# Down stage of a two-layer transformer block: another order on each engine, two integer buffers, four query stores a batch, scale maxima by TensorE

## What was changed

The maxima: the row maxima are spread on a diagonal (identity times the maximum of each partition), a matmul with a matrix of ones puts them on every partition, and VectorE reduces them. In the up stage the zeroing of the padded part of `h` is split, the larger part after the first integers. In the down stage the integers of batch b >= 1 go to the space of batch b-1 in `h`; ACT, VectorE and TensorE have another order; the scratch for queries has another layout and is stored with four transfers a batch of 128 partitions (8 heads) each; `b_o` is added by GpSimd at the start of the heads stage.

```diff
-    def on_pool(pool):
-        pool.wait_ge(top_done, 1)
-        nc.gpsimd.partition_all_reduce(top_all, top, P, REDUCE_MAX).then_inc(all_done, 1)
+        chain.link(nc.vector.tensor_reduce(top, m["row_max"][:, col, 0:B], AX_X, ALU.max))
+        nc.vector.tensor_scalar(diag, m["ident"][:, :], top, None, ALU.mult).then_inc(diag_done, 1)
...
+        dve.wait_ge(all_full, 1)
+        chain.link(nc.vector.tensor_reduce(top_all, bank, AX_X, ALU.max))
+    def on_pe(pe):
+        pe.wait_ge(diag_done, 1)
+        nc.tensor.matmul(bank, ones, diag, start=True, stop=True).then_inc(all_full, 1)
...
 # up stage, GpSimd
-            nc.gpsimd.memset(h[I_LAST:P, IC - 1, :], 0.0).then_inc(pad_done, 1)
+            nc.gpsimd.memset(ones[:, :], 1.0).then_inc(ones_done, 1)
+            pool.wait_ge(ones_done, 1)
+            nc.gpsimd.memset(h[I_LAST:P, IC - 1, 0:S], 0.0).then_inc(pad_done, 1)
             pool.wait_ge(pad_done, 1)
+            pool.wait_ge(int_done, 1)
+            nc.gpsimd.memset(h[I_LAST:P, IC - 1, S:], 0.0).then_inc(pad_done, 1)
...
 # down stage
+    def h_int(b):
+        if b == 0:
+            return m["gate_up"][:, :].rearrange("p (k s) -> p k s", k=IC)
+        return h[:, :, (b - 1) * S:(b - 1) * S + S // 2].bitcast(BF16)
-                    for g in range(2):
-                        for part in range(2):
-                            sp.dma_start(m["q_scr"][b:b + 1, 2 * c + g, part].rearrange("o d h s -> (o h) d s"),
-                                         q1(b, part, c)[64 * g:64 * g + 64].bitcast(F32)).then_inc(q1_out[b % 2], 16)
+                    for part in range(2):
+                        sp.dma_start(m["q_scr"][b, part, :, NH // KC * c:NH // KC * (c + 1)].rearrange("d h s -> h d s"),
+                                     q1(b, part, c).bitcast(F32)).then_inc(q1_out[b % 2], 16)
 # ACT: integers(b) no longer waits for down_full; the order of a step i
+            rounding(1)
             integers(0)
-            rounding(1)
             for i in range(B + 2):
+                if i + 2 < B:
+                    rounding(i + 2)
+                if i + 1 < B:
+                    integers(i + 1)
                 if i >= 2:
                     q_high(i - 2)
-                if i + 1 < B:
-                    integers(i + 1)
-                if i + 2 < B:
-                    rounding(i + 2)
                 if 1 <= i <= B:
                     x_high(i - 1)
 # VectorE
                 if i < B:
                     scale_down(i)
-                if 1 <= i <= B:
-                    normalise(i - 1)
                 if i >= 2:
                     q_low(i - 2)
+                if 1 <= i <= B:
+                    x_low(i - 1)
                 if i < B:
                     statistics(i)
-                if 1 <= i <= B:
-                    x_low(i - 1)
                 if i + 2 < B:
                     clip(i + 2)
+                if i < B:
+                    normalise(i)
 # GpSimd
-                    nc.gpsimd.tensor_tensor(xs(i - 1), xs(i - 1), bo, ALU.add).then_inc(s["x_biased"], 1)
 # TensorE
-            for i in range(B + 1):
-                if i >= 1:
+            for i in range(B + 2):
+                if i >= 2:
+                    project(i - 2)
+                if 1 <= i <= B:
                     turn(i - 1)
                 if i + 1 < B:
                     down(i + 1)
-                if i >= 1:
-                    project(i - 1)
 # heads stage
-                q = m["q_scr"][bass.ds(b, 1), g].rearrange("o a d h s -> (o a d) (h s)")
+                q = m["q_scr"][bass.ds(b, 1), :, :, GH * g:GH * g + GH].rearrange("o a d h s -> (o a d) (h s)")
+            pool.wait_ge(s["bo_in"], 16)
+            for b in range(B):
+                nc.gpsimd.tensor_tensor(x[:, b * ST:(b + 1) * ST, :], x[:, b * ST:(b + 1) * ST, :],
+                                        bo_row[:, :].unsqueeze(1).broadcast_to([P, ST, D]), ALU.add)\
+                    .then_inc(s["x_biased"], 1)
```

More of the change, by code:

```diff
@@ L122, in build @@
         m["pairs"] = [banks[:, n:n + 2, :] for n in range(0, 8, 2)]
-        m["q_scr"] = nc.dram_tensor("q_scratch", (B, NG, 2, DH, GH, S), F32).ap()
+        m["q_scr"] = nc.dram_tensor("q_scratch", (B, 2, DH, NH, S), F32).ap()
         m["k_scr"] = nc.dram_tensor("k_scratch", (B, NG, 2, DH, GH, S), F32).ap()
@@ L775, with quant_scale @@
 WO1, WF, UF, WI, UI, WC, UC, WXO, UCO = range(9)
-def quant_scale(m, sb, which):
+def quant_scale(m, sb, which, ones, diag):
     nc, A, sem = m["nc"], m["A"], m["sem"]
-    exp_done, top_done, all_done = (sem(f"{which}_{k}") for k in ("exp_done", "top_done", "all_done"))
+    exp_done, diag_done, all_full = (sem(f"{which}_{k}") for k in ("exp_done", "diag_done", "all_full"))
     work = sb(f"{which}_work", [P, 8])
@@ L785, in quant_scale @@
     col = 0 if which == "x_scale" else 1
+    bank = m["psum"][7][:, 0:P]
     def on_act(act):
@@ L790, in on_dve @@
     def on_dve(dve, chain, between=None):
-        nc.vector.tensor_reduce(top, m["row_max"][:, col, 0:B], AX_X, ALU.max).then_inc(top_done, 1)
+        chain.link(nc.vector.tensor_reduce(top, m["row_max"][:, col, 0:B], AX_X, ALU.max))
+        nc.vector.tensor_scalar(diag, m["ident"][:, :], top, None, ALU.mult).then_inc(diag_done, 1)
         if between:
@@ L796, in on_dve @@
         chain.link(nc.vector.reciprocal(sig, one_e))
-        dve.wait_ge(all_done, 1)
+        dve.wait_ge(all_full, 1)
+        chain.link(nc.vector.tensor_reduce(top_all, bank, AX_X, ALU.max))
         chain.link(nc.vector.tensor_tensor(part, sig, top_all, ALU.mult))
@@ L800, in on_dve @@
         chain.link(nc.vector.reciprocal(m["scales"][:, col, 1:2], m["scales"][:, col, 0:1]))
-    def on_pool(pool):
-        pool.wait_ge(top_done, 1)
-        nc.gpsimd.partition_all_reduce(top_all, top, P, REDUCE_MAX).then_inc(all_done, 1)
-        pool.wait_ge(all_done, 1)
-    return on_act, on_dve, on_pool
+    def on_pe(pe):
+        pe.wait_ge(diag_done, 1)
+        nc.tensor.matmul(bank, ones, diag, start=True, stop=True).then_inc(all_full, 1)
+    return on_act, on_dve, on_pe
 def ffn_up(m, sb):
@@ L822, in ffn_up @@
     up_sx = sb("up_sx", [P, IC])
-    on_act, on_dve, on_pool = quant_scale(m, sb, "x_scale")
+    ones, diag_x = sb("ones", [P, P]), sb("diag_x", [P, P])
+    on_act, on_dve, on_pe = quant_scale(m, sb, "x_scale", ones[:, :], diag_x[:, :])
     scale_ready, ratio_done, clip_done, int_done = (sem(f"up_{k}") for k in ("scale_ready", "ratio_done", "clip_done",
@@ L828, in ffn_up @@
     raw_in, raw_hi, raw_lo, chain_s, pad_done = (sem(f"up_{k}") for k in ("raw_in", "raw_hi", "raw_lo", "chain", "pad_done"))
+    ones_done = sem("up_ones_done")
     passed = {k: sem(f"up_passed_{k}") for k in ("sp", "act", "dve")}
@@ L941, in _ @@
             quantise(0)
-            dve.wait_ge(pad_done, 1)
+            dve.wait_ge(pad_done, 2)
             with dve.Fori(0, B - 1) as b:
@@ L948, in _ @@
         def _(pool):
-            on_pool(pool)
-            nc.gpsimd.memset(h[I_LAST:P, IC - 1, :], 0.0).then_inc(pad_done, 1)
+            nc.gpsimd.memset(ones[:, :], 1.0).then_inc(ones_done, 1)
+            pool.wait_ge(ones_done, 1)
+            nc.gpsimd.memset(h[I_LAST:P, IC - 1, 0:S], 0.0).then_inc(pad_done, 1)
             pool.wait_ge(pad_done, 1)
+            pool.wait_ge(int_done, 1)
+            nc.gpsimd.memset(h[I_LAST:P, IC - 1, S:], 0.0).then_inc(pad_done, 1)
+            pool.wait_ge(pad_done, 2)
             def cut(n):
@@ L995, in batch @@
                         transposes(b + 1)
+            pe.wait_ge(ones_done, 1)
+            on_pe(pe)
             transposes(0)
@@ L1012, in ffn_down @@
     nc, A, sem, x, h, psum = m["nc"], m["A"], m["sem"], m["x"], m["h"], m["psum"]
-    h_int = m["gate_up"][:, :].rearrange("p (k s) -> p k s", k=IC)
     scaled = sb("scaled", [P, ST, D])
@@ L1020, in ffn_down @@
     ones = sb("ones", [P, P])
-    bo_row = sb("bo_row", [P, D])
     round_c = sb("round_c", [P, 2])
@@ L1024, in ffn_down @@
     stats, mv, rs, var_eps = sb("stats", [P, ST, 6]), sb("mv", [P, ST, 2]), sb("rs", [P, ST]), sb("var_eps", [P, ST])
-    on_act, on_dve, on_pool = quant_scale(m, sb, "h_scale")
+    on_act, on_dve, on_pe = quant_scale(m, sb, "h_scale", ones[:, :], xn[:, 0, 0:P])
     names = ("scale_ready", "diag_done", "row_full", "row_done", "rounded", "clipped", "h_ready", "down_full",
              "scaled_done", "x_new", "ln_done", "rs_done", "xn_done", "xt_full", "xt_hi", "xt_lo", "q_full", "q_hi", "q_lo",
-             "x_biased", "chain", "pool", "bo_in", "ones_done")
+             "chain", "pool", "ones_done", "ones_of_pool")
     s = {k: sem(f"down_{k}") for k in names}
@@ L1046, in _ @@
         def _(sp):
-            sp.dma_start(bo_row[:, :], A["L1_xattn_b_o"].partition_broadcast(P)).then_inc(s["bo_in"], 16)
             for b in range(B):
@@ L1050, in _ @@
                     sp.wait_ge(s["q_lo"], KC * b + c + 1)
-                    for g in range(2):
```

(49 more changed lines are left out.)

## The program it belongs to

```python
x = x + L0_xattn(layernorm(x), ctx, ctx, mask, ...)          # x: 8 batches, 512 tokens, 256 channels
x = x + L0_ffn(layernorm(x), clip_x, clip_down, w_gate, w_up, w_down)
x = x + L1_xattn(layernorm(x), ctx, ctx, ..., b_o)           # 16 heads of 16 channels
x = x + L1_ffn(layernorm(x), ...)                            # a scan over the 8 batches

# L0_ffn: one scale for the whole activation tensor, twice
def act_fake_quant(v, clip):
    scale = sigmoid(clip) * max(abs(v)) / 127
    return clip(round(v / scale), -128, 127) * scale
xq = act_fake_quant(x, clip_x)
h  = act_fake_quant(silu(xq @ gate.T) * (xq @ up.T), clip_down)   # 704 channels
return h @ weight_fake_quant(w_down).T
# start of L1_xattn
Q = layernorm(x) @ W_q.T + b_q ;  ...  ;  return attn @ W_o.T + b_o
```

## The kernel as it stood

| what | value |
|---|---|
| median of 3 runs | 1268.26 us (1265.88 to 1269.09) |
| the profiled execution | 1266.7 us, span 1264.9 us |
| busy over the span | PE 81%, DVE 69%, ACT 54%, POOL 21% |
| up stage's scale, 303.0 to 316.0 us | PE idle all 13 us |
| down stage | 390.5 to 529.3 us |
| 433 to 480 us (four batches) | PE busy 33.33, DVE 41.18, ACT 32.07, POOL 23.50 us; PE clock 0.93 |
| 500 to 530 us | PE busy 5.59, DVE 3.82 us; DMA share 0.24, 93 GB/s |
| first fortieth of the span | 201 GB/s |
| heads, 600 to 1200 us | PE busy 582.58 of 600 us |

### Its profile

How to read it: one execution, slowest core, us unless ns; L and a number is a source line. 1 busy time by engine, 2 the same in 40 slices (tenths; PEclk the granted TensorE clock), 3 DMA queues, 4 the chain that set the end, 5 groups by cost and what they waited for, 6 DMA issues and landing times. The chain is left out here.

```text
span 1264.9 us, 19412 instructions
## 1 busy us (share of the span) xinstructions
PE 1022.2 (81%) x5497; PEld 672.8 (53%) x5504; DVE 878.5 (69%) x1698; ACT 682.7 (54%) x1150; POOL 259.7 (21%) x290
## 2 busy tenths in 40 slices
PE   1899999990773667058999999999999999999880
PEld 0688877880321445023446656566566665665560
DVE  5578888886795797166786686766867668675326
ACT  4455555552784673005656665666656666556422
POOL 3114444452230554230000010000100001000013
PEclk9999999995896788558999999999999999999985
DMA  6533333320100022222222222222222122210007
GB/s 201 189 106 106 105 105 105 105 88 9 33 28 10 18 87 93 98 82 80 81 76 80 62 72 65 72 74 66 66 69 69 65 75 66 71 40 19 1 18 236
DMA packets 79695, 97.66 MB, mean 77 GB/s; under 512 B 39328, under 2 KB 60704, under 8 KB 75552
## 3 DMA queue, kind: packets, MB, share of 16 engines
q1 hardware_dynamic: 74208, 91.25, 23.8%
q10 hardware_dynamic: 5440, 5.83, 1.4%
HBM read 66.40 MB, written 30.15 MB: 76 GB/s over the span
## 5 line engine op out<-in xcount | busy, mean ns | idle before, releaser
L1568 DVE TENSOR_REDUCE heads_minus_max<-banks 128x1 f32<-128x512 f32 x512 | 342.3, 687 | 179.0 <-PE banks L1699 176.6
L1490 ACT ACTIVATE heads_prob<-banks 128x512 f32<-128x512 f32 x512 | 293.1, 595 | 194.7 <-PE banks L1687 184.5
L1699 PE MATMUL banks<-heads_k_stack,heads_q_stack 96*128 96x512 f32 x512 | 216.2, 427 | 42.7 <-DMA heads_k_stack<-k_scratch 38.4
L1687 PE MATMUL banks<-heads_q_stack,heads_k_stack 98*128 98x512 f32 x512 | 221.2, 434 | 8.4 <-DMA heads_q_stack<-heads_shift_lo 7.2
L1687 PEld LDWEIGHTS banks<-heads_q_stack,heads_k_stack 98*128 98x128 f32 x512 | 96.8, 189 | 121.4 <-ACT heads_prob L1490 93.1
L1699 PEld LDWEIGHTS banks<-heads_k_stack,heads_q_stack 96*128 96x128 f32 x512 | 100.4, 197 | 74.3 <-DMA heads_k_stack<-k_scratch 39.4
L1712 PE MATMUL banks<-heads_prob,heads_values 128*32 128x512 f32 x1024 | 137.2, 608 | 1.2 <-ACT heads_prob L1490 0.4
L1658 POOL TENSOR_TENSOR heads_var_eps<-heads_mv,heads_eps_c 128x4 f32<-128x4 f32 x8 | 1.6, 199 | 557.6 <-DVE heads_mv L1629 557.6
L1671 PE MATMUL banks<-heads_x_parts,weights 128*128 128x512 f32 x288 | 85.7, 409 | 3.2 <-DVE heads_x_parts L1587 3.2
L1671 PE MATMUL banks<-c_parts,weights 128*128 128x512 f32 x288 | 84.1, 404 | 0.0
L1671 PEld LDWEIGHTS banks<-heads_x_parts,weights 128*128 128x128 f32 x288 | 53.0, 192 | 25.4 <-ACT heads_gate_g L1524 5.9
(11 more groups left out here) (236 smaller groups left out, 1730.0 us busy)
## 6 DMA issues: line engine op xcount, KB each, us to landing
heads_q_stack<-q_scratch SPq DMA_DIRECT2D x64, 256.0 KB
heads_k_stack<-k_scratch SPq DMA_DIRECT2D x64, 256.0 KB
mask_in<-in_mask SPq DMA_DIRECT2D x8, 1024.0 KB, 5.6
k_scratch<-attend_k SPq DMA_DIRECT2D x64, 128.0 KB
v_scratch<-attend_v SPq DMA_DIRECT2D x32, 168.0 KB, 6.1
heads_values<-v_scratch SPq DMA_DIRECT2D x32, 168.0 KB, 12.5
ctx_in<-in_ctxT SPq DMA_DIRECT2D x8, 512.0 KB, 6.4
x<-in_x SPq DMA_DIRECT2D x8, 512.0 KB, 6.1
```

The lines of the kernel that those rows point to most:

```text
L1490: nc.scalar.activation(prob[:, kc % 2, head, :], s2[st % 2], ACT.Exp, scale=0.25).then_inc(s["exp_done"], 1)
L1568: nc.vector.tensor_reduce(minus_max[:, ahead // 16 % 2, tile, head:head + 1], s1[st % 2], AX_X, ALU.max, negate=True).then_inc(s["max_done ...
L1687: nc.tensor.matmul(s2[st % 2], k_st[g][0:ROWS, head, kc * P:(kc + 1) * P], q_st[g][0:ROWS, head, :], start=True, stop=True).then_inc(s["s2 ...
L1699: nc.tensor.matmul(s1[st % 2], q_st[g][0:FULL, head, tile * P:(tile + 1) * P], k_st[g][0:FULL, head, :], start=True, stop=True).then_inc(s ...
```

## On the chip

Faster: a run takes 3.1% less time than it did.

The changed kernel takes 1227.63 us (median of four runs, 1226.51 to 1228.92) beside 1267.07 us for the kernel before (also four runs): the ratio is 0.9689 (95% interval 0.9668 to 0.971), 39.4 us less. The profiled execution spans 1224.8 us instead of 1264.9.

The account below looks back on a forecast made before the run. Outside the heads stage, uncovered waits at the scales, VectorE's batch period and the store tail were to lose 9, 9 and 15 us, 33 in sum: 1235 us, between 1223 and 1251.

Parts of the forecast that it names:

- The scales: Up and down stages: waits for GpSimd's maximum shrink by about 4 + 3 us, the stretched multiplication by 2.7: 9 us.
- The period: Down stage: the period of a batch, bounded by VectorE, falls from 11.7 to 10 us, giving about 9 us.
- The tail: End of the down stage: query stores with 8 heads outermost run at twice the rate of 4, saving 15 us.
- Stores at the old rate: Down stage: if the stores keep their 102 GB/s, they bound the stage and only some 17 us go.
- The bias additions: Heads stage: the moved additions, 8 x 2.4 us, fall where GpSimd waits.
- The way to slower: Down stage: VectorE awaits ACT's query part every batch, period 14 us, stores keep their rate: 1275 us; slower 0.04.

## Afterwards

### Why the prediction was right, and where it was not

The main cause of the 39.4 us is the down stage (33.5 of the 40.1 us between the two traces), and in it the query stores first, the engines' orders second. With stores of four heads outermost in place of eight, the changed kernel takes 1246.0 us instead of 1227.6: 18.4 us. With the old orders on VectorE, ACT and TensorE and a single buffer for the integers it takes 1243.7 us: 16.1 us. With GpSimd's maxima and the old zeroing it takes 1239.4 us: 11.75 us. These add up to 46, more than 39.4, because the two gains in the down stage lean on each other. With stores of four heads all other parts together gained 21.3 us; less the 11.75 of the scales that leaves about 10 us for the orders and the buffer, an estimate by subtraction, where they are worth 16.1 beside fast stores.

**The forecast was 1235 us, 33 us less; measured were 1227.6 and 39.4.** It added 9 us at the two scales, 9 by a shorter period of the down stage and 15 at its tail, where the last stores land. By the traces it is 11.0, 12.0 and 17.1.

**The scales: right in kind, mis-sized.** The sum took 4 and 3 us for the two waits on GpSimd and 2.7 for the multiplication stretched by the zeroing. The up stage lost 6.7 us as taken, the down stage's scale 4.4 instead of 3: there VectorE does not wait for the maximum at all, since the matmul runs beside its other work.

**The period: near in size, the wrong reason.** The forecast was 10 us instead of 11.7: VectorE bounds the period, its normalisation would no longer collide with GpSimd's addition to x, and the bias addition was gone; about 1 us of waiting for GpSimd's power (the inverse root that the normalisation needs) was allowed for. The period became 9.7. But with VectorE's old order alone put back, and the normalisation at 3.4 us again, the period is 10.4. In its new place the normalisation takes 2.0 us less and waits 1.19 us for the power, so 0.7 a batch is left. The other 1.2 us come with the orders of ACT and TensorE and the second buffer: with all of them as before the period is 11.6 again, and from the first to the last normalisation pass 76.5 us, beside 75.8 in the kernel before, 69.4 with VectorE's old order alone and 65.05 in the changed kernel. As the bias additions are absent from that stage in the run with all old orders, they had no visible part in the old period.

The step that failed is "VectorE bounds it". In the kernel before, VectorE also waited 5.0 us for ACT's part of x in three batches (430 to 465 us), 2.65 of them in the first row here; the second row is the addition to x that runs beside a normalisation:

```profile
439.34 1.29 DVE L1161 TENSOR_TENSOR ffn_down_xT<-banks,ffn_down_xT 128x512 fp32r<-128x512 f32 x2 [2.65 <-ACT ffn_down_xT L1077]
...
443.57 2.44 POOL L1197 TENSOR_TENSOR x<-x,ffn_down_scaled 128x1024 f32<-128x1024 f32 x1 [5.51 <-DVE ffn_down_scaled L1137]
```

With all old orders and one buffer VectorE waits 3.1 us for ACT's part of x in the same stretch; with its old order alone the trace lists no such wait. So the old period was VectorE's work and a wait for ACT, and that the forecast of 10 came near 9.7 is partly luck. Which of the two orders and the buffer takes the wait away stays open.

The Trainium skill's page "SBUF — State Buffer", section "Who interferes with whom", calls the port pair that VectorE and GpSimd share an exclusive lock, held for a whole instruction, not a share of bandwidth. The traces agree: GpSimd's 128x4 addition, 0.20 us when alone, took 1.62 us beside VectorE's clipping and ended 0.05 us after it, and the normalisation took 3.40 us beside a 2.44 us addition of GpSimd and 1.38 us alone.

**The tail: right in its mechanism.** The forecast read a flat 102 GB/s at a quarter of the DMA time as four of sixteen engines, one for each head outermost, and expected twice that with eight. The bursts reach about 200 GB/s at half the time. With eight stores a batch of eight heads each, 128 KB as before, the rate still reached 186 GB/s and the kernel took 1228.5 us; with four heads the rate was 102 GB/s in the old layout and orders and in the new. A store of four heads also reads half the partitions, which no run separates from the heads. From the last normalisation to the heads stage the kernel before took 13.25 + 20.07 us (to the end of ACT's last query, and from there on), the one with all old orders, one buffer and the new stores 10.99 + 8.67, the changed kernel 8.01 + 8.21. So the stores gave 13.7 us there, where 15 were taken, and the orders 3.4 more, which the forecast had not counted anywhere. Those 3.4 come with VectorE's order: put back alone, it makes the stretch 11.44 + 8.14.

The Trainium skill's page "DMA: Bandwidth & Descriptors", section "Why a DMA increments its semaphore by 16 and not by 1", says that a DMA issued from SP runs on the largest number of engines, up to 16, that divides the slowest dimension of both of its access patterns. The traces agree: 4 heads gave a busy share of 0.24, 8 gave about 0.5.

**Stores at the old rate: right in kind.** For that case the forecast was that the stores bound the stage and only about 17 us go. With four heads outermost ACT waited 6.5 to 8.05 us for a query buffer in each of the last three batches, and 21.3 us went (1267.3 to 1246.0).

**The bias additions: right.** They take 18.78 us of GpSimd in the heads stage, where it was idle, and heads and finish span 735.3 us after and 735.6 before.

**The way to slower did not come.** It was that VectorE would wait in every batch for ACT's part of the queries, behind rounding and integers; in the trace of the changed kernel VectorE has no idle time before its own part (at 439.84 us, for one), and the period shrank.

### What to carry to other kernels

When a transfer runs at a flat rate and the DMA busy share is a plain fraction such as a quarter, look at its slowest dimension before its size: here 4 against 8 heads outermost was 102 against 200 GB/s. When two engines share the blame for a period, take the waits of each out of the trace before pricing a collision; a moved instruction can get a new wait at its new place (here 1.19 us, against 2.0 saved). And the gains of parts need not add where they share a stage (here 46 us put back one by one, against 39.4 together): put back each part alone, with the others left in, before naming the cause.

### What the runs showed that was not expected

A GpSimd all-reduce over the partitions costs twice. With GpSimd's maxima put back beside the late zeroing, GpSimd idles 6.37 us before the all-reduce of the up stage (5.89 in the down stage), and 6.96 us before its next tensor operation after it, while memsets run in between without delay. In the changed kernel, without an all-reduce, the same operation starts 0.07 us after the same memset. With the zeroing in one piece straight after the all-reduce the second gap passes mostly while GpSimd has to wait for other engines anyway; behind the late zeroing it came onto the path, and the kernel took 1243.4 us instead of the 1236 expected. The Trainium skill's page "GPSIMD Engine Reference", section "Instruction dispatch", puts the first call of a freshly loaded kernel at about 6 us of code loading that no instruction of the profile shows; the gaps here, 5.9 to 7.7 us with no releaser, agree in size, though no run shows the loading itself.
